# Attention scores in a fused layer: the third matmul of each PSUM bank is issued right after the first two

### What is the reference?

```python
xn = layernorm(x)                                  # x: 16 x 2048 x 1024, f32
q, k, v = xn @ w_q, xn @ w_k, xn @ w_v             # head dimension 128
A = softmax(q @ k.T / sqrt(128))                   # 2048 x 2048 per sequence
s = ((A @ v) * head_dim_mask) @ w_o
w = int4_quantized(kernel)                         # 1024 x 1024
g = silu(xn @ w + bias + (xn @ a) @ b)
out = x + s * g
```

### What does the change do?

Before, a round emitted Qh·Kh and Qh·Kl for the four banks (eight matmuls), and then Ql·Kh for the four banks, each followed by the emission of the bank's maximum. After, the second loop over the banks is gone: a bank's Ql·Kh and its maximum are emitted directly behind its Qh·Kh and Qh·Kl. The instructions, their operands and their waits are the same.

```diff
         for qb in range(16):
             qsl = slice(qb * 128, (qb + 1) * 128)
+            pm_last = None
             for kb4 in range(4):
                 ks = slice(kb4 * 512, (kb4 + 1) * 512)
                 plan.emit("tensor", mk_mm(PS[:, ks], Qh[:, qsl], Kh[:, ks],
...
                                   ps_bank[kb4]))
                 plan.emit("tensor", mk_mm(PS[:, ks], Qh[:, qsl], Kl[:, ks],
                                           False, False))
-            pm_last = None
-            for kb4 in range(4):
-                ks = slice(kb4 * 512, (kb4 + 1) * 512)
                 t_b = plan.emit("tensor", mk_mm(PS[:, ks], Ql[:, qsl],
                                                 Kh[:, ks], False, True),
                                 inc=s_pe)
```

### What does the profiler show before the change?

The page is one execution under the profiler, slowest core; times in us unless marked ns, Lnnn a source line. Parts: engine busy times, 40 slices in busy tenths (PEclk is TensorE's granted clock), DMA queues, the critical chain, the costliest instruction groups (busy, mean ns, idle before and its releaser), DMA issues.

```text
span 1232.1 us, 12407 instructions; the slowest of 8 cores (1222.2 to 1232.1 us)
## 1 busy us (share of the span) xinstructions
PE 918.9 (75%) x4385; PEld 497.9 (40%) x4453; DVE 426.5 (35%) x632; ACT 347.3 (28%) x662; POOL 21.7 (2%) x30
## 2 busy tenths in 40 slices
PE   0746354888885888888891889788886888979895
PEld 0423131555563334344331544365655334343342
DVE  2656664333322122221304574323232113132303
ACT  1322332454541211102011352444452120111110
POOL 4010000000000000000000000000000000000000
PEclk9987686999997999999996799999998899999998
DMA  5340311000001104040304320000001112314032
GB/s 175 125 133 16 120 35 51 2 1 1 1 1 69 65 4 171 35 171 35 114 24 170 136 104 1 1 1 1 1 1 53 50 35 95 110 68 137 3 134 103
DMA packets 25311, 78.54 MB, mean 64 GB/s; under 512 B 3601, under 2 KB 6673, under 8 KB 25250
## 3 DMA queue, kind: packets, MB, share of 16 engines
q1 hardware_dynamic: 18338, 52.57, 12.9%
q10 hardware_dynamic: 4608, 16.78, 3.3%
q0 software_dynamic: 2304, 8.39, 2.1%
HBM read 60.95 MB, written 16.78 MB: 63 GB/s over the span
## 4 chain that ended last, share of the span: by engine, by line
PE 59%; DVE 16%; ACT 11%; DMA 7%; issue 6%; DVEq 0%; POOL 0%; ACTq 0%; SPq 0%; another core or an unknown queue 0%; POOLq 0%
PE PA L162 46%; PE PS L162 8%; PE PF L162 5%; DVE xfl L412 3%; ACT xfh L199 3%; DVE nm L234 3%; DMA y<-xq 3%; ACT A_sb L208 2%; DVE g_sb L194 2%; ACT ATf L199 2%; DVE xq L189 2%; DMA xq<-x 1%; DMA wstpair<-kern 1%; DVE ssum L234 1%; DVE kq_y L189 1%
## 5 line engine op out<-in xcount | busy, mean ns | idle before, releaser
L162 PE MATMUL PA<-xfh,q_sb 128*128 128x512 bf16 x496 | 126.0, 397 | 7.9 <-DVE xa_l L194 3.8
L162 PE MATMUL PA<-xfl,q_sb 128*128 128x512 bf16 x496 | 121.1, 381 | 1.0 <-issue 0.2
L208 ACT ACTIVATE g_sb<-PA,invsc 128x512 f32<-128x512 f32 x64 | 43.6, 687 | 274.8 <-PE PA L162 198.5
L162 PE MATMUL PA<-ATf,Vt 128*128 128x256 f32 x512 | 114.2, 382 | 7.7 <-ACT ATf L199 7.7
L412 DVE TENSOR_TENSOR xfl<-PF,xfh 128x1024 bf16<-128x1024 f32 x32 | 39.2, 1225 | 223.9 <-ACT xfh L199 223.9
L208 ACT ACTIVATE A_sb<-PS,nmax 128x512 f32<-128x512 f32 x128 | 86.2, 685 | 107.3 <-DVE nmax L234 107.3
L162 PEld LDWEIGHTS PA<-ATf,Vt 128*128 128x128 f32 x512 | 96.8, 191 | 26.3 <-issue 13.8
L234 DVE TENSOR_REDUCE nm<-PS 128x1 f32<-128x512 f32 x128 | 79.5, 684 | 65.0 <-PE PS L162 65.0
L162 PE MATMUL PS<-identf,xn_tm 128*128 128x128 f32 x256 | 38.8, 312 | 67.3 <-DVE xn_tm L183 55.0
L162 PE MATMUL PF<-identf,xn_tm 128*128 128x128 f32 x256 | 44.6, 331 | 51.6 <-DVE xfl L412 41.2
L162 PE MATMUL PS<-Kh,Qh 128*128 128x512 bf16 x114 | 46.5, 408 | 44.3 <-ACT A_sb L208 40.9
(11 more groups left out here) (131 smaller groups left out, 1145.3 us busy)
## 6 DMA issues: line engine op xcount, KB each, us to landing
wstpair<-x SPq DMA_DIRECT2D x64, 512.0 KB, 4.8
xq<-x SPq DMA_DIRECT2D x32, 512.0 KB, 4.5
y<-xq ACTq DMA_DIRECT2D x32, 512.0 KB, 5.5
wstpair<-kern POOLq DMA_DIRECT2D x16, 512.0 KB, 3.9
wstpair<-wq SPq DMA_DIRECT2D x1, 512.0 KB, 6.0
wstpair<-wk SPq DMA_DIRECT2D x1, 512.0 KB, 7.2
wstpair<-wv SPq DMA_DIRECT2D x1, 512.0 KB, 4.0
wstpair<-wo SPq DMA_DIRECT2D x1, 512.0 KB, 4.1
```

Source lines behind the costliest of these rows:

```text
L162: e.matmul(o, l, r, start=st, stop=sp, is_transpose=t))
L208: e.activation(o, i, f, bias=b, scale=s, accum_out=a)),
```

### What were the times without the change?

| | before |
|---|---|
| time, median of 3 (lowest to highest) | 1237.09 us (1235.5 to 1238.41) |
| time of the profiled execution | 1233.62 us |
| its span, slowest core | 1232.1 us |
| PE busy | 918.9 us, 75% |
| DVE busy | 426.5 us, 35% |
| ACT busy | 347.3 us, 28% |

### What happened to the run time?

The edit saved 1.6% of the run time.

The kernel takes 1219.48 us (median of 10 runs), against 1238.94 us for the kernel before (median of 10, with the runs beside it). The ratio is 0.9844, with a 95% interval of 0.9817 to 0.9871: about 19.3 us less, with the interval from 16 to 23 us.

The account below looks back on a forecast made before the run. The prediction took a chain hopping between engines, not one full engine, to end a round in attention. Its terms, 13.8 + 3.7 + 2 + 1.2 = 20.7 us gained, gave 1216 us, between 1211 and 1223 us.

Parts of the forecast that it names:

- 1.15 us in each of twelve even rounds behind AV, 13.8 us: Attention, six even rounds per sequence: only the last bank's maximum follows the matmul block, so exponentials and AV come 1.15 us earlier.
- the odd rounds from the third on gain nothing: Attention, odd rounds from the third on: their maxima end under AV, which waits for the copies, so 0 us gained.
- an even round without AV ahead saves three of its four maxima, 1.85 us; one such round in each sequence, 3.7 us: Attention, matmuls waiting bank by bank for exponentials: bank 3's maximum starts where the first of four did, 1.85 us saved.
- about 1 us in each sequence's first round after its first block, at the lower clock level, and 1.2 us for the first block of the second sequence: Attention's early rounds: about 1 us each where TensorE binds more; block 0 gains 1.2 in the second sequence, nothing in the first.
- denser matmuls could bring the clock down, but the stage runs at the full level already: Attention's twelve score blocks and following AV at the lower clock: about 1332 us; nothing pointed to it; slower 0.02.

### Why was the prediction right, and which step of it was wrong?

The prediction was 1216 us, a gain of 20.7 us; measured were 1219.48 us and about 19.3 us.

**The main cause** of the gain is that VectorE takes each bank's maximum while TensorE still works on the later banks, in the even rounds. A round is 128 queries: a block of twelve matmuls, three for each of four PSUM banks, then the four maxima, whose negated maximum releases the exponentials. A pair of rounds ends in AV, the product of the pair with V (32 matmuls, 7.1 us). AV waits for copies that ScalarE makes behind the even round's exponentials, and these wait for its maxima: from the even round's first exponential to the next AV it is 4.88 us after the change and 4.87 before, so AV comes earlier by just what the maxima gain. With the new matmul order but the maxima held back until the ninth matmul, as before, the kernel took 1236.57 us, ratio 1.0003 to the kernel before: no gain in time could be measured. With the new order in the even rounds alone it took 1218.92 us, which is the whole gain within the intervals.

- *Step: 1.15 us in each of twelve even rounds behind AV, 13.8 us.* Right. From the ninth matmul of a block to its first exponential it is 2.23 us after and 3.38 before, 1.15 us less. The four maxima take 2.63 us instead of 2.48, because they now follow the banks' pace of 0.65 us. A pair of rounds takes 18.48 us instead of 19.61, and every other pair 19.02 instead of 20.16.
- *Step: the odd rounds from the third on gain nothing.* Right. With the new order in the odd rounds alone the kernel took 1236.71 us, ratio 0.9987 (0.9968 to 1.0007), and a pair of rounds still 19.61 us. The odd round's negated maximum came 0.6 us earlier and was of no use, since the next even round lies behind AV.
- *Step: an even round without AV ahead saves three of its four maxima, 1.85 us; one such round in each sequence, 3.7 us.* This is the step that failed. It saved 0.60 us in each sequence, 1.2 in all. The prediction looked at the matmuls and the maxima and overlooked what stands between them in VectorE's queue: the sum of the round before, which waits for the fourth exponential, and its reciprocal. Bank 0 was complete about 1.4 us before its maximum started (third matmul at 222.07, which released a maximum after 0.48 us elsewhere; maximum at 223.97). With sum and reciprocal moved behind the maxima, the same round went from 3.82 us before to 2.02 us, 1.80 us less: the size of the term was right for a kernel in which the queue is free. The 0.60 us that were saved are not an overlap of maxima and matmuls either: with the matmul order alone, the maxima held back, the round took 3.21 us against 3.22 with the whole change. Behind AV the sum is long done when the maxima come, so the twelve even rounds were not touched by it.
- *Step: about 1 us in each sequence's first round after its first block, at the lower clock level, and 1.2 us for the first block of the second sequence.* About right. The two rounds gained 0.74 and 0.87 us (7.87 to 7.13 and 7.39 to 6.52 us between the negated maxima on the slowest cores), and the first block 1.15 us (5.06 to 3.91 us from its first matmul to its first exponential).
- *Step: denser matmuls could bring the clock down, but the stage runs at the full level already.* They did not bring it down, and the stage was not wholly at the full level before. Attention ran at a granted clock of 0.97 and 0.96 before, 0.98 and 0.99 after. In the kernel before, the clock fell to the lower level two to four times in each core's attention; on the slowest core, 269.3 to 272.7 us is one such stretch (granted 0.50). The round it lies in took 7.51 us instead of 6.74 between the negated maxima, and its pair 20.89 us; without such a stretch, pairs took 20.16 and 19.61 us in turn, and this one was a 20.16 by its place. The kernel after has no such stretch behind its first two rounds. This is not what most of the gain is made of: with the matmul order alone the clock was 0.98 and 0.99 too, and the time that of the kernel before.

The terms as measured give 13.8 + 1.2 + 1.6 + 1.15 = 17.8 us, inside the interval of the gain (16 to 23 us). The two attentions together, from the first score matmul to the end of the last AV, took 343.1 us before and 323.2 after (medians over the cores of the profiled executions): 19.9 us less. The 2.1 us above the terms fit the two to four stretches at the lower clock level, about 0.7 us each in the pair named, which are gone. So the forecast of 20.7 us came as close as it did partly by luck: a term 2.5 us too large and some 2 us that it did not foresee nearly cancel.

One point stays open. With the matmul order alone, attention was 339.9 us, 3.2 us shorter than before (the two times 0.60 us, and the stretches at the lower level, of which it has none), and yet its time did not fall measurably. In its trace the rest of the program was longer, 888.0 against 883.4 us, and between the attentions the clock was at the lower level for 78.5 us instead of 70.0 (medians over the cores). But the rest spreads by 11 us over the cores of one execution (878.2 to 889.1 us before), so single traces don't decide about such sizes.

Two statements of the Trainium skill bear on this. "TensorE: Matmul & The Clock Gate", in the section "Architectural detail: the array is 16× 32×32, not 1× 128×128", says that VectorE and ScalarE work through their queues strictly in order; the trace agrees, with a maximum that could have started about 1.4 us earlier behind a sum that still waited. "PSUM — Partial Sum Buffer", in its summary of rules for kernel authors, advises to read PSUM during matmuls from a bank other than the one written; a maximum here reads its bank while the matmuls write the later ones, now in more of its time than before, and it cost the same (mean 687 ns, 684 before).

### What carries over to other kernels?

When a tile is summed from several matmuls and another engine reads it bank by bank, finish one bank before starting the next: the total of matmuls is the same, but the reader then ends about one bank behind TensorE instead of three (here its last maximum ended 0.80 us after the last matmul, and 1.94 us before the change). Count the gain only in the rounds where the reader's chain releases the next long step (here 12 of 32 gave 1.15 us each, and the odd rounds under AV gave nothing). Before counting on an early start, read the reader's queue: whatever is emitted ahead, however small, and waits for something later, holds back all that is behind it: here a sum of four numbers and a reciprocal took back 1.2 of the 1.8 us that a round without AV ahead could have gained.

### What did the runs show that was not expected?

Two small VectorE instructions of 0.16 us each, a sum of four numbers and a reciprocal, cost 1.2 us in a round where they stood ahead of ready maxima (3.22 against 2.02 us), nearly four times their own length, because the first of them waited for another engine. The new matmul order by itself left attention without the short stretches at the lower clock level that the kernel before had (granted 0.50, two to four on each core); why it did was not tested. And a wait of TensorE that grows need not cost anything: its idle time before AV went from 0.48 to 1.13 us in the pairs compared, since the odd round's scores are done earlier and AV waits for the same copies.
